# Graph network kernel: how the setup counts marks, orders the first layer norm and turns the step rows

### What does this kernel compute?

```python
h = jnp.maximum(_layernorm(x, axis=-1), 0.0)
# stage 0
agg_src = segment_sum(h[src], dst, 6250)
agg_edge = segment_sum(edge_attr_128, dst, 6250)
x = x + relu(concatenate([h, agg_src, agg_edge], axis=1) @ W.T + b)
# stage 1: two mean-aggregating convolutions
h = jnp.maximum(_layernorm(x, axis=-1), 0.0)
for (W_l, b_, W_r) in ((W1_l, b1, W1_r), (W2_l, b2, W2_r)):
    agg = segment_sum(h[src], dst, 6250) / maximum(degree, 1)
    h = relu(agg @ W_l + b_ + h @ W_r)
x = x + h
```

### What was edited?

- Marks: the comparison writes its 8 x 112 columns grouped by remainder modulo 7, against a table of its own, so that the operand that TensorE loads for each count is 112 neighbouring columns and not every seventh. The turning of the weights on TensorE comes behind the counts.
- TensorE takes the halves of the steps ahead of the lists. VectorE makes several tables (`iota2k`, `iota16`, `pick`) and the aggregates of the layer norm at later places of its order, and the two values of the norm behind the starts of the steps.
- The step rows are turned behind the first products, in other banks, beside the turning of the table fields, and no longer ahead of them.
- The first products are evicted in pairs of blocks: ScalarE writes the high part of one pair of each four blocks, VectorE that of the other pair, and the low parts and the other half for both. The checks of the edge list's order stand on VectorE behind the third pair of blocks.
- VectorE waits for the cleared edge table later in the build loop.

```diff
@@ -81,7 +81,7 @@
...
     HOLDERS = NWIN // PER
-    MARKS = NWIN + PER + 1
+    MARKS = (PER + 1) * HOLDERS
...
@@ -214,7 +214,10 @@
...
-        iota2k = place(11804, SPAD // 2).bitcast(F16)
+        marks_i = place(12828, MARKS).bitcast(I32)
+        marks16 = place(12828 + MARKS, MARKS // 2).bitcast(F16)
+        assert 6656 + TBLK * MARKS // 2 <= 12828
+        iota2k = edge_t[:, 5300:5300 + SPAD // 2].bitcast(F16)
...
@@ -750,6 +754,7 @@
...
             pool.iota(iota_i, [[1, SPAD]], base=0, channel_multiplier=0)
+            pool.iota(marks_i, [[1, PER + 1], [PER, HOLDERS]], base=0, channel_multiplier=0)
...
@@ -835,14 +840,6 @@
...
             pe.wait_ge(S["idents_ready"], 1)
-            pe.wait_ge(S["weights_in"], 16 * 5)
-            pe.wait_ge(S["bias_in"], 16 * 3)
-            for k in range(3):
-                pe.matmul(ps_mix[0][:, k, :], ones[0:1, :], bias[0:1, k, :], start=True, stop=True)
-            for k, to in enumerate((1, 0, 2)):
-                mm = pe.transpose(ps_mix[1][:, to, :], w_in[:, k, :], ident[:, :])
-            mm.then_inc(S["weights_up"], 1)
...
@@ -851,9 +848,17 @@
...
                 for j in range(PER + 1):
-                    mm = pe.matmul(flat[0][0:HOLDERS, j:j + 1], cmp16[:, b, j:j + PER * (HOLDERS - 1) + 1:PER], ones16[:, 0:1],
+                    mm = pe.matmul(flat[0][0:HOLDERS, j:j + 1], cmp16[:, b, j * HOLDERS:(j + 1) * HOLDERS], ones16[:, 0:1],
                                    start=False, stop=b == TBLK - 1, skip_group_check=True)
             mm.then_inc(S["tw_up"], 1)
+            pe.wait_ge(S["weights_in"], 16 * 5)
+            pe.wait_ge(S["bias_in"], 16 * 3)
+            for k in range(3):
+                pe.matmul(ps_mix[0][:, k, :], ones[0:1, :], bias[0:1, k, :], start=True, stop=True)
+            for k, to in enumerate((1, 0, 2)):
+                mm = pe.transpose(ps_mix[1][:, to, :], w_in[:, k, :], ident[:, :])
+            mm.then_inc(S["weights_up"], 1)
+
...
@@ -880,6 +885,14 @@
...
+            pe.wait_ge(S["half_ready"], 1)
+            pe.matmul(flat[0][:, 32:64], zeros16[:, 0:P], zeros16[:, 0:32], start=True, stop=True)
+            for j in range(PER):
+                pe.wait_ge(S["half_ready"], j + 1)
+                for b in range(SBLK):
+                    mm = pe.matmul(flat[0][:, 32 + 2 * b:34 + 2 * b], halves[j % 5][0:HOLDERS, b * P:(b + 1) * P], pairs16[:, j, :],
+                                   start=False, stop=j == PER - 1, skip_group_check=True)
+                mm.then_inc(S["half_taken"], 1)
...
@@ -890,31 +903,11 @@
...
-            pe.wait_ge(S["half_ready"], 1)
-            pe.matmul(flat[0][:, 32:64], zeros16[:, 0:P], zeros16[:, 0:32], start=True, stop=True)
...
                 mm = pe.matmul(flat[1][96:97, at:at + PER * (HOLDERS // 2 - 1) + 1:PER], c_end[:, j:j + 1],
                                identz[0:HOLDERS, 1 + odd:HOLDERS + odd:2], start=True, stop=True, skip_group_check=True)
             mm.then_inc(S["rows_up"], 1)
-            pe.wait_ge(S["tables_ready"], 1)
-            for k, col in enumerate((off_f, w_next)):
-                if k == 1:
-                    pe.wait_ge(S["step_row_taken"], 1)
-                for b in range(SBLK):
-                    mm = pe.matmul(banks[0:1, b // 4, (b % 4) * P:(b % 4 + 1) * P], col[:, b:b + 1], ident[:, :], start=True, stop=True)
-                mm.then_inc(S["step_row_up"], 1)
-            pe.wait_ge(S["viol_ready"], 1)
-            pe.matmul(flat[1][0:1, 0:5], ones[:, 0:1], viol, start=True, stop=True).then_inc(S["viol_up"], 1)
-
-            pe.wait_ge(S["step_row_taken"], 2)
-            pe.wait_ge(S["words_taken"], WORDS)
             pe.wait_ge(S["norms_ready"], 1)
 
...
@@ -922,7 +915,7 @@
...
-                        pe.wait_ge(S["g0_taken"], b - 3)
+                        pe.wait_ge(S["g0_taken"], (b - 4) // 2 * 2 + 2)
                     pe.matmul(banks[:, b % 4, 0:2 * D], hT0[t % 2][:, (b - b0) * P:(b - b0 + 1) * P], w_l0[:, 0:2, :].rearrange("p k f -> p (k f)"),
                               start=True, stop=True).then_inc(S["g0_up"], 1)
...
@@ -937,16 +930,28 @@
...
 
+            def step_row(col):
+                for b in range(SBLK):
+                    mm = pe.matmul(flat[b // 4][0:1, (b % 4) * P:(b % 4 + 1) * P], col[:, b:b + 1], ident[:, :], start=True, stop=True)
+                mm.then_inc(S["step_row_up"], 1)
+            pe.wait_ge(S["tables_ready"], 1)
...
+            step_row(off_f)
             pe.wait_ge(S["field_ready"], 1)
...
                 mm.then_inc(S["field_up"], 1)
+            pe.wait_ge(S["step_row_taken"], 1)
+            step_row(w_next)
             pe.wait_ge(S["list_field"], 1)
+            pe.wait_ge(S["step_row_taken"], 2)
             for k in range(2):
                 for c in range(LBLK):
                     mm = pe.transpose(flat[0][:, (k * LBLK + c) * P:(k * LBLK + c + 1) * P], list_f[:, k, c, :], ident[:, :])
             mm.then_inc(S["list_turned"], 1)
+
+            pe.wait_ge(S["viol_ready"], 1)
+            pe.matmul(flat[3][0:1, 300:305], ones[:, 0:1], viol, start=True, stop=True).then_inc(S["viol_up"], 1)
...
@@ -1142,19 +1147,6 @@
...
-            act.wait_ge(S["rows_up"], 3)
-            act.activation(ends_row, flat[1][96:97, 0:NDUO], ACT.Copy).then_inc(S["words_taken"], 1)
...
-            act.wait_ge(S["step_row_up"], 1)
-            act.activation(quarts[:, :, :, 0:HALF], nines, ACT.Copy).then_inc(S["words_taken"], 1)
-            act.wait_ge(S["words_taken"], 4)
...
-            act.wait_ge(S["step_row_up"], 2)
-            act.activation(quarts[:, :, :, HALF:HALF + 2], nines[:, :, :, PARTS[0][1] - 1::PARTS[1][1] - PARTS[0][1]], ACT.Copy).then_inc(S["words_taken"], 1)
...
             act.wait_ge(S["norm_ready"], 1)
...
@@ -1166,10 +1158,10 @@
...
+                n = min(2, b1_ - b0)
                 act.wait_ge(S["norms_ready"], 1)
-                for b in range(b0, b1_):
-                    act.wait_ge(S["g0_up"], b + 1)
-                    act.activation(G[0][:, b, 0:D], banks[:, b % 4, 0:D], ACT.Copy, scale=up[:, 0:1]).then_inc(S["g0_high"], 1)
+                act.wait_ge(S["g0_up"], b0 + n)
+                act.activation(G[0][:, b0:b0 + n, 0:D], banks[:, 0:n, 0:D], ACT.Copy, scale=up[:, 0:1]).then_inc(S["g0_high"], 1)
...
@@ -1180,10 +1172,23 @@
...
+            act.wait_ge(S["rows_up"], 3)
+            act.activation(ends_row, flat[1][96:97, 0:NDUO], ACT.Copy).then_inc(S["words_taken"], 1)
+            steps = edge_banks[0:1, :, :].rearrange("p a c -> p (a c)")[:, 0:NSTEP].rearrange("p (a s) -> p a s", s=STEPS_ROW)
+            nines = steps.rearrange("p a (q k) -> p a q k", k=HALF)
+            act.wait_ge(S["step_row_up"], 1)
+            act.activation(quarts[:, :, :, 0:HALF], nines, ACT.Copy).then_inc(S["words_taken"], 1)
+            act.wait_ge(S["words_taken"], 4)
+            act.sem_inc(S["step_row_taken"], 1)
...
             for c in (1, 3):
...
+            act.wait_ge(S["step_row_up"], 2)
+            act.activation(quarts[:, :, :, HALF:HALF + 2], nines[:, :, :, PARTS[0][1] - 1::PARTS[1][1] - PARTS[0][1]], ACT.Copy).then_inc(S["words_taken"], 1)
+            act.wait_ge(S["words_taken"], 5)
+            act.sem_inc(S["words_taken"], 1)
+            act.sem_inc(S["step_row_taken"], 1)
             act.wait_ge(S["list_turned"], 1)
...
@@ -1324,7 +1329,7 @@
...
             dve.tensor_scalar(k_next, kcol[:, 0:1], 1.0, None, ALU.add)
-            link(dve.tensor_copy(iota2k, iota_i))
+            link(dve.tensor_copy(marks16, marks_i))
...
@@ -1336,7 +1341,7 @@
...
             for b in range(TBLK):
-                dve.tensor_scalar(cmp16[:, b, :], iota2k[:, 0:MARKS], markw[:, b:b + 1], None, ALU.is_gt).then_inc(S["cmp_ready"], 1)
+                dve.tensor_scalar(cmp16[:, b, :], marks16, markw[:, b:b + 1], None, ALU.is_gt).then_inc(S["cmp_ready"], 1)
...
@@ -1350,8 +1355,6 @@
...
-            dve.wait_ge(S["pick_iota"], 1)
-            dve.tensor_scalar(pick, pick_i, 0.0, None, ALU.is_equal).then_inc(S["pick_ready"], 1)
...
@@ -1366,9 +1369,6 @@
...
-            link(dve.tensor_copy(iota16[:, :], iota2k[:, 0:IOTA]))
-            dve.tensor_copy(iota_a, iota_f[:, 0:LO_A].unsqueeze(2).broadcast_to([P, LO_A, STEPS_ROW]))
-            dve.tensor_copy(iota_b, iota_f[:, 0:LO_B].unsqueeze(2).broadcast_to([P, LO_B, STEPS_ROW]))
...
@@ -1377,11 +1377,10 @@
...
-            for b in range(BLOCKS):
-                ins = dve.bn_aggr(mean_var[:, b, :], bn[:, b, :])
-            link(ins)
-            dve.sem_inc(S["stats_ready"], 1)
-
+            link(dve.tensor_copy(iota2k, iota_i))
+            dve.tensor_copy(iota16[:, :], iota2k[:, 0:IOTA])
+            dve.wait_ge(S["pick_iota"], 1)
...
@@ -1394,21 +1393,26 @@
...
+            for b in range(BLOCKS):
+                ins = dve.bn_aggr(mean_var[:, b, :], bn[:, b, :])
+            link(ins)
+            dve.sem_inc(S["stats_ready"], 1)
+
...
             link(dve.tensor_copy(c_end, flat[0][0:HOLDERS, 16:16 + PER]))
...
```

(105 more changed lines are left out.)

### What did one profiled run look like?

How to read it: one execution, slowest core, us unless ns; L and a number is a source line. 1 busy time by engine, 2 the same in 40 slices (tenths; PEclk the granted TensorE clock), 3 DMA queues, 4 the chain that set the end, 5 groups by cost and what they waited for, 6 DMA issues and landing times.

```text
span 1532.9 us, 36735 instructions
## 1 busy us (share of the span) xinstructions
PE 1393.4 (91%) x12165; PEld 1255.0 (82%) x12166; DVE 823.2 (54%) x1874; ACT 493.1 (32%) x1424; POOL 656.9 (43%) x767
## 2 busy tenths in 40 slices
PE   5574999999999999998999997999999899998976
PEld 5552999999999998897888876888888788887755
DVE  4756899888888888872455554422222222221111
ACT  0183013455688888771233222211111110000000
POOL 2231000111111112127177777264777736577772
PEclk9696999999999999999999999999999999999988
DMA  5002778888899898886445546465666656566562
GB/s 160 17 25 73 231 207 233 243 237 257 260 265 269 264 274 255 256 251 220 136 151 204 195 131 187 159 185 165 207 190 206 174 174 210 182 223 211 162 176 62
DMA packets 284676, 294.53 MB, mean 192 GB/s; under 512 B 19413, under 2 KB 250016, under 8 KB 284624
## 3 DMA queue, kind: packets, MB, share of 16 engines
q1 hardware_dynamic: 235541, 213.75, 44.8%
q0 software_dynamic: 26016, 69.24, 15.9%
q10 hardware_dynamic: 23067, 10.89, 2.5%
HBM read 245.70 MB, written 48.11 MB: 192 GB/s over the span
## 4 chain that ended last, share of the span: by engine, by line
PE 51%; POOL 25%; issue 10%; ACT 4%; DMA 2%; DVE 2%; ACTq 0%; DVEq 0%; POOLq 0%
POOL shared L821 25%; PE edge_banks L1003 18%; PE edge_banks L1039 16%; PE banks L977 10%; PE edge_banks L999 3%; DMA shared<-g_rows,list_src 2%; PE edge_banks L1070 1%; ACT shared L1212 1%; ACT own L1175 1%; PE banks L1057 1%; ACT banks L1207 1%; PE banks L926 1%; ACT g_even L1172 1%; ACT edge_t L1165 0%; POOL edge_t L794 0%
## 5 line engine op out<-in xcount | busy, mean ns | idle before, releaser
L821 POOL DMA_INDIRECT shared<-g_rows,list_src x555 | 541.5, 976 | 274.8 <-issue 170.0
L1039 PE MATMUL edge_banks<-g_even,shared 128*128 128x257 f16 (+1 forms) x3822 | 447.7, 274 | 5.6 <-DMA shared<-counts 4.7
L1039 PEld LDWEIGHTS edge_banks<-g_even,shared 128*128 128x128 fp8e3 x3822 | 374.4, 98 | 65.3 <-issue 4.8
L1003 PE MATMUL edge_banks<-shared 128*128 128x128 f32 x2744 | 339.7, 276 | 0.0
L1003 PEld LDWEIGHTS edge_banks<-shared 128*128 128x128 f32 x2744 | 323.6, 193 | 0.0
L801 POOL DMA_DIRECT2D counts<-shared x156 | 76.4, 490 | 462.3 <-ACT shared L1212 445.0
L1584 DVE SCALAR_TENSOR_TENSOR shared<-edge_banks,shared,own 128x128 f32<-128x128 f32 x98 | 34.4, 351 | 385.5 <-PE edge_banks L1039 335.8
L1039 PE MATMUL edge_banks<-shared 128*128 128x256 f16 x1911 | 226.4, 273 | 0.9 <-DVE own L1566 0.9
L1512 DVE TENSOR_TENSOR shared<-iota,shared 128x3528 f16<-128x3528 f16 x98 | 195.5, 1995 | 46.5 <-PE banks L977 46.1
L1212 ACT ACTIVATE shared<-banks 128x392 uint16<-128x392 f32 x312 | 152.1, 488 | 189.7 <-PE banks L977 179.9
L1039 PEld LDWEIGHTS edge_banks<-shared 128*128 128x128 fp8e3 x1911 | 185.7, 97 | 31.6 <-DVE own L1566 1.2
(11 more groups left out here) (273 smaller groups left out, 1040.3 us busy)
## 6 DMA issues: line engine op xcount, KB each, us to landing
shared<-in_edge_attr SPq DMA_DIRECT2D x195, 512.0 KB, 4.6
shared<-counts SPq DMA_DIRECT2D x117, 784.0 KB, 4.6
counts<-shared POOLq DMA_DIRECT2D x156, 196.0 KB, 3.9
shared<-g_rows,list_src POOLq DMA_INDIRECT x555
shared<-hot_rows SPq DMA_DIRECT2D x20, 304.0 KB
g_rows<-g_even SPq DMA_DIRECT2D x1, 3136.0 KB, 15.0
g_rows<-shared ACTq DMA_DIRECT2D x49, 64.0 KB
g_rows<-g_even ACTq DMA_DIRECT2D x49, 64.0 KB
```

Source lines behind the costliest of these rows:

```text
L821: pool.indirect_dma_start(ring_g[k % 2][:, t, 0:2 * D], None, g_rows[r], bass.IndirectOffsetOnAxis(ap=list_src[:, at + t:at + t + 1], axis ...
L1003: mm = pe.matmul(edge_wide[bank][:, :, at], ring[:, bank * GROUP_TILES + j, :], hot_dst[u][:, k, (j - 1) * SPREAD:j * SPREAD].unsqueeze(1) ...
L1039: mm = pe.matmul(acc[s][:, 0:wide], stream8[slot][:, order[h], :], G[r % 2][:, order[h], 0:wide], start=h == 0, stop=h == BLOCKS - 1, skip ...
```

### What were the times without the change?

| | |
|---|---|
| time, median of 3 runs | 1538.59 us (1536.7 to 1539.45) |
| the profiled execution's own time | 1534.58 us |
| its span | 1532.9 us |
| mean granted TensorE clock | 0.964 |
| PE busy | 1393.4 us (91%) |
| PEld (weight loads) | 1255.0 us (82%) |
| DVE busy | 823.2 us (54%) |
| ACT busy | 493.1 us (32%) |
| POOL busy | 656.9 us (43%) |

### Did it help?

Change in run time: -1.6%.

The changed kernel took 1512.1 us (median of 4 runs, 1510.85 to 1512.94), the kernel before 1537.64 us (median of 4 runs, the 3 shown above and one more, 1530.68 to 1539.45). The ratio is 0.9841 with a 95% interval of 0.9809 to 0.9874, which at 1537.64 us is 19 to 29 us less. The profiled execution of the changed kernel has a span of 1509.6 us, against 1532.9 us.

What follows compares the result with a forecast made beforehand. The setup was taken as a chain across engines that the build loop must await, so time saved there moves all the rest. Sum: 23.5 - 0.9 + 1, about 24 us less, giving 1514.5 us, range 1509 to 1522.

Steps and rivals of the forecast that it cites:

- The checks: First products: about 5.6 us on VectorE within that stretch, giving back the 4 us that the pairs save.
- the later wait for the cleared table: Build loop: waiting later for the cleared edge table frees VectorE from the release by GpSimd, 0 to 2 us.
- The counts of the marks: Setup, TensorE: with neighbouring columns the counts end with the comparisons, near 20 us instead of 38.8.
- The starts of the steps: Setup, ahead of the first norm: expected near 53 us instead of 72.6, and the norm's inputs as early.
- The gather's wait for the key table: Setup: gather waits for the key table in DRAM, near 25 us; with the weights' turning about 3 us go back.
- The first turning: TensorE, start of the first products: near 61 us instead of 85.31, 24 us earlier.
- lists and scales: What TensorE waits for ahead of the first turning; the lists have 6.2 us of matmuls behind the halves.
- A turn of four blocks: First products: pairs bring a turn from 3.03 us, paced by ScalarE, to about 2.65, bounded by TensorE's 2.6.
- the pairs' 4 us: First products: evicting in pairs shortens the turns, 4 us less over the stretch.
- The step rows beside the tables: Table stage behind the first products: step rows turned there cost at most 0.5 us.
- the flag: A cost of 0.4 us, named with the step rows beside the tables; the prediction says no more of it.

### Why was the prediction right, and where it was off?

The main cause of the gain of 25.5 us (1537.64 to 1512.1 us): the setup runs as one chain across the engines, two parts of it were shortened, and the build loop starts 20.8 us earlier (152.6 to 131.8 us). The first part is the counting of the marks. The new way of counting, put alone into the kernel before, brought the build loop forward by 11.0 us: 8.0 us are the neighbouring columns (with every seventh column again in the changed kernel the build loop started 8.0 us later), and 3 us by subtraction the earlier begin of the counts. The second part is the new order of the setup, worth 9 us: with the marks changed and the old order kept, the build loop started at 141.6 us, and with both at 132.6. Its largest single piece is that the step rows no longer stand ahead of the first norm: put back there, they delayed the build loop by 14.4 us. The checks, now among the first products, take part of it back: with the checks moved out of the products the build loop started 6.2 us earlier. The eviction in pairs, the halves ahead of the lists and the later wait for the cleared table were not taken alone; what is said of them below is read from the traces. The parts do not add up exactly, as each was taken alone. The kernels of these trials carried two register operations more than the kernels before and after, a maximum with zero ahead of waits of the build loop on TensorE and on ScalarE; so all but the 11.0 us are differences to the changed kernel with the same two operations, whose build loop starts at 132.6 us.

The prediction said 1514.5 us with a sum of 24 us less, that the setup is the chain, and that time won on it reaches the end. The last held in all trials: whatever moved the build loop's start, from 6 us earlier to 14 us later, moved the whole time the same way and, within 2 us, by as much. Point by point:

- The counts of the marks were expected to end near 20 us, no dearer than other matmuls of the kernel (98 of them in 2.75 us, 28 ns each). They took 95 ns each and ended at 25.0 us. This term was mis-sized, by 5 us. The cheap matmuls loaded 128 columns, the counts load 112. With 91 of the 104 counts loading 128 columns they took 4.79 us, no longer than the comparisons that feed them, and the build loop started 6.0 us earlier. With every seventh column and all else as changed the counts took 18.91 us, so the step between columns costs 9.05 us and the load of 112 columns the next 5. The clock is not the cause: it was granted at 1.00 in all three countings, and the cheap matmuls took their 2.75 us at 0.50. The Trainium skill agrees on the second: "TensorE: Matmul & The Clock Gate", section "Weight-path perf modes — Fast Weight Load (FWL) and DoubleRow", says that the fast load is on when the number of weights is 128 and the type is not FP32. On the first, one figure of the Trainium skill does not hold here: "SBUF — State Buffer", section "Door 1: The DMA port swizzle", says that bf16 can be strided by up to 8 elements for free, and here a step of 7 elements of fp16, which is as wide, made 182 ns of 95. The same passage says that each access that crosses to a new 16-byte line pays a penalty; at 14 bytes a step seven of eight do, and with that the measurement agrees.
- The starts of the steps were expected near 53 us instead of 72.6. The terms that the prediction gives for it (about 18.8 us of counting, 3 given back, 2.5 of table work, 3.2 of a wait) add to 16.5 us and not to 19.6. The difference is as large as the layer norm's aggregates (3.33 us), which moved behind the comparison of the gathered rows and are not in that sum. The starts came at 57.9 us, late by the 5 us of the counts: with 128 columns loaded they came at 52.8. The gather's wait for the key table, part of the 3 us, cost nothing: with the first gather issued at 26.2 us in both kernels, VectorE compared its rows at 44.72 us in the changed kernel and at 39.64 with 128 columns loaded.
- The first turning was expected near 61 us and came at 65.64. The 5 us are those of the counts: with 128 columns loaded it came at 60.57. The rest of that term, lists and scales as the last waits ahead of it, was right.
- A turn of four blocks was expected to take 2.65 us instead of 3.03 and took 2.67.
- The checks were expected to stall the first products by about 5.6 us and to give the pairs' 4 us back. By these two terms the first table row gains 22.4 us and not the 23.5 of the prediction's sum. The stretch from the first turning to that row took 41.6 us before and 43.9 after. With the checks moved to where VectorE is idle it took 36.5 us, against 44.2 in the same kernel with the checks among the products. So without the checks it is 5.1 us shorter than before, and the checks gave back 7.8 us: TensorE, after 5.48 us of waiting, went on at a granted clock of 0.54.
- The step rows beside the tables were expected to cost 0.5 us and the flag 0.4. From the first table row to GpSimd's first clearing it took 15.7 us before (126.89 to 142.57) and 14.7 after (109.54 to 124.24). The step row there keeps the granted clock at 1.00, where it had fallen to 0.50 after TensorE's idle time, and the 14 field turnings take 1.75 us and not 3.22. The sign of this term was wrong, by 1.9 us in all.
- The later wait for the cleared table was expected to bring 0 to 2 us. From GpSimd's first clearing to the first matmul of the build loop it took 10.05 us before and 7.55 after, 2.5 us less; with the two register operations it took 8.0. The wait was not put back alone.

Up to the build loop the sum was 3 us too high (24 against 20.8): the counts brought 5 us less, 1.1 us were the addition, and the last two terms brought 3.4 us more. That the median still fell as far as forecast, and 1.5 us further, is in part luck. In the profiled runs the rounds took 3.6 us less than in the kernel before, with the same code; over eight profiled kernels they took 834.0 to 838.6 us, and the cause of that spread is open. And the 4 runs of the kernel before were on the long side: further runs of it had medians of 1534.39 and 1535.97 us, against which the gain is 22 to 24 us.

### What carries over to other kernels?

Price a matmul by one that loads the same number of columns with the same step, not by one that streams as much: here 112 columns at a step of 7, 112 neighbouring ones and 128 took 182, 95 and at most 46 ns. In a chain across engines look at the order within each engine: work that only the end needs goes into the idle time of its engine, best where it also keeps TensorE's granted clock up. And a block of work put into a tightly buffered loop can cost all of its length and more where TensorE falls idle: here 5.5 us of VectorE's work cost 7.8 us, and 6.2 at the start of the next stage.

### What did the runs show of the hardware that was not expected?

- Two register operations ahead of waits, one on TensorE for each run of steps and one on ScalarE for each eviction, made the build loop, in which TensorE is busy for 97% of the time, 9 us longer (537.2 to 546.4 us between the starts of its first and last step matmuls). By the medians the kernel became some 17 us slower (ratios to the kernel before of 0.9950 with them and 0.9841 without), by the two profiled executions 12.8 us; what they cost outside the loop, and each of the two alone, stays open.
- While GpSimd cleared 128x6400 words (124.67 to 130.10 us), VectorE's comparisons and products of two fp16 operands took 0.31, 0.45, 0.30 and 1.99 us (the last one began 1.6 us before the clearing ended), the same as in the kernel before, where the clearing had ended. "SBUF — State Buffer", section "SBUF: two separate sides", of the Trainium skill says that such an operation contends only with a GpSimd operation that reads SBUF, and these rows agree. Early in the same kernel, a cast of 128x14 words took 4.82 us beside GpSimd's clearings and index tables (5.10 to 9.92 us), and ended only when they had (9.88 us).
